# Layer 0's expert weights and routing weights made ready inside the sigmoid stage, value products in twos, and all rows of a head's group used in the softmax scores

### Which function is being tuned?

```python
# layer 0, attention: 16 heads of 8
Q, K, V = x_h * sign(bv_q), x_h * sign(bv_k), x_h * sign(bv_v)
scores = einsum('bqhd,bkhd->bhqk', Q, K) * SCALE
attn = where(causal, sigmoid(scores * 4.0), 0.0)
out = einsum('bhqk,bkhd->bqhd', attn, V)
# layer 0, experts: 32 of 64 rows, 4 chosen for each token, and a shared one of 128 rows
h = silu(xf @ w1e + b1e) * (xf @ w3e + b3e)
y = y + we[:, None] * (h @ w2e + b2e)
# layer 1, attention: 16 heads of 8, with a relative position term
att = softmax((einsum('bhqd,bhkd->bhqk', q, k) + att_pos) * attn_scale)
y = einsum('bhqk,bhkd->bqhd', att, v) @ Wproj.T
# layer 1, experts: 16 of 176 rows, 4 chosen for each token, and a shared one of 352 rows
```

### Which lines change?

1. Layer 0's expert weights (`Weights`) are held in tiles that live through both stages. In the sigmoid stage SyncE loads them in nine pieces of 768 columns into a staging tile, and VectorE splits them into the high and low parts, two steps after each half from the 17th of 32 on. The experts stage of layer 0 splits nothing; that of layer 1 is as before.
2. The steps of choosing the experts go two to a half. The routing weights are turned in eight pairs of tiles after halves 20 to 27, into the unused columns of the accumulator; VectorE saves them, SyncE stores them ahead of the last two pairs of heads and fetches the first four shares ahead of the last.
3. The sigmoid stage takes the key blocks of a half in a mixed order, and emits the value products of two slots together, every second slot; `LAG` goes from 3 to 4 and `KEPT` from 12 to 10 buffers.
4. The stages of attention no longer wait for their stores of y at their end; the experts stages wait for them before they load y.
5. In the softmax stage the score products contract over 31 rows instead of 24 (32 instead of 25 with the row of the maxima, which moves to row 31). The rows between hold zeros in q, by a memset ahead of the first loads, and ones in k.
6. In layer 1's experts the split of the projection's weights comes after chunk 7.

```diff
+class Weights:
+
+    def __init__(self, nc, ctx, layer, early, shared):
+        k, K = layer.index, len(layer.chunks)
+        self.layer, self.early, self.shared = layer, early, shared
+        self.inter = 64 if k == 0 else 176
...
+        if early:
+            self.hi = [tile(f"w{m}_hi", [P, early * P], F32R) for m in (1, 3, 2)]
+            self.lo = [tile(f"w{m}_lo", [P, early * P], F32R) for m in (1, 3, 2)]
+        if k == 0:
+            self.b1, self.b3, self.b2 = tile("b1", [P, K]), tile("b3", [P, K]), tile("b2", [P, D])
+        if shared:
+            self.share = tile("share", [P, SHARES, CH])
+        self.small, self.hi_ready, self.lo_ready = sem("small"), sem("hi_ready"), sem("lo_ready")
+        self.loaded = [sem(f"loaded{s}") for s in range(2)]
+        self.share_loaded = [sem(f"share_loaded{s}") for s in range(SHARES)]
...
+def weights_pieces(weights, step):
+    return [(m, a, min(a + step, weights.early * P)) for m in range(3) for a in range(0, weights.early * P, step)]
+
+
+def weights_loaded(weights, d, eng, stage, step):
+
+    k, slots = weights.layer.index, len(stage)
+    if k == 0:
+        eng.dma_start(weights.b1[:], d["b1"]).then_inc(weights.small, 16)
+        eng.dma_start(weights.b3[:], d["b3"]).then_inc(weights.small, 16)
+        eng.dma_start(weights.b2[0:weights.layer.E + 1, :], d["b2"]).then_inc(weights.small, 16)
+    yield
+    for i, (m, a, b) in enumerate(weights_pieces(weights, step)):
+        if i >= slots:
+            eng.wait_ge(weights.lo_ready, i - slots + 1)
+        to = stage[i % slots][:, 0:b - a]
+        if m == 2:
+            eng.dma_start(to.rearrange("p (c n) -> p c n", n=D),
+                          d[f"w2_{k}"][a:b].rearrange("(c p) n -> p c n", p=P)).then_inc(weights.loaded[i % slots], 16)
+        else:
+            eng.dma_start(to, d[f"w{2 * m + 1}_{k}"][:, a:b]).then_inc(weights.loaded[i % slots], 16)
+        yield
+
+
+def weights_split(weights, eng, stage, step):
+
+    slots = len(stage)
+    for i, (m, a, b) in enumerate(weights_pieces(weights, step)):
+        eng.wait_ge(weights.loaded[i % slots], 16 * (i // slots + 1))
+        eng.tensor_copy(weights.hi[m][:, a:b], stage[i % slots][:, 0:b - a]).then_inc(weights.hi_ready, 1)
+        yield
+        eng.wait_ge(weights.hi_ready, i + 1)
+        eng.tensor_tensor(weights.lo[m][:, a:b], stage[i % slots][:, 0:b - a], f32(weights.hi[m][:, a:b]),
+                          ALU.subtract).then_inc(weights.lo_ready, 1)
...
-    KEPT = 12
-    HELD, LAG = 9, 3
+    KEPT = 10
+    HELD, LAG = 9, 4
+    TURN, STEP = 20, 6 * P
+    UPPER, LOWER = (0, 7, 1, 6, 2, 5, 3, 4), (0, 3, 1, 2)
...
+        stage = [sb["yT"][:, i * STEP:(i + 1) * STEP] for i in range(2)]
...
+            return (pair, 1, UPPER[i]) if i < NB else (pair, 0, LOWER[i - NB])
...
+            loading = weights_loaded(weights, d, sp, stage, STEP)
             for pair in range(PAIRS):
+                if pair == PAIRS - 2:
+                    sp.wait_ge(router.cw_saved, NB)
+                    sp.dma_start(scr["cw"][0:router.layer.E + 1, :], sb["cwT"][0:router.layer.E + 1, :]).then_inc(router.cw_stored, 16)
+                if pair == PAIRS - 1:
+                    sp.wait_ge(router.cw_stored, 16)
+                    for n in range(SHARES):
+                        share_out(weights, scr, sp, weights.share, n)
+                for _ in range(3 if pair == 0 else 1 if pair >= 8 else 0):
+                    next(loading, None)
                 sp.wait_ge(y_saved, 2 * pair + 1)
                 for hd in range(2):
                     store(2 * pair, hd)
...
+                if pair >= 8:
+                    next(loading, None)
...
-            weights_stored(router, sb, scr, sp)
-            for s in range(2):
-                sp.wait_ge(y_stored[s], 64 * PAIRS)
...
+                    wait(pe, router.cw_saved, min(h - 1 - TURN, NB))
...
-                                            start=(kt == 0), stop=(kt == 4 * x + 2 * c + 1))
+                                            start=(kt == 0), stop=(kt == (4 if x else 1 + c)))
                 ins.then_inc(pv_done, 1)
+                if n + 1 == last_of(h) and 0 <= h - TURN < NB:
+                    turned(h)
+
+            def turned(h):
+                if h == TURN:
+                    pe.wait_ge(router.cw_ready, 1)
+                for i in range(2):
+                    ins = pe.transpose(acc[h % 2][0:router.layer.E + 1, QUARTER + i * P:QUARTER + (i + 1) * P],
+                                       router.cw[:, 2 * (h - TURN) + i, :], sb["const"][:, C_ID:C_ID + P])
+                ins.then_inc(router.cw_turned, 1)
 
             valued = 0
             for n in range(SLOTS + LAG):
                 if n < SLOTS:
                     scores(n)
-                if n >= HELD:
+                if n >= HELD and n % 2 == 1:
                     while valued <= n - LAG:
                         values(valued)
                         valued += 1
-            pe.wait_ge(sig_done, SLOTS)
-            weights_turned(router, sb, pe, banks)
...
...
-            choosing = choose(router, sb, dve, then, router.sc, NT)
+            choosing, splitting = choose(router, sb, dve, then, router.sc, NT), weights_split(weights, dve, stage, STEP)
             for h in range(2 * PAIRS):
                 dve.wait_ge(pv_done, last_of(h))
                 wait(dve, y_stored[h % 2], 64 * (h // 2))
+                if 0 <= h - TURN < NB:
+                    at = 2 * (h - TURN) * P
+                    dve.wait_ge(router.cw_turned, h - TURN + 1)
+                    dve.tensor_copy(sb["cwT"][0:router.layer.E + 1, at:at + 2 * P],
+                                    acc[h % 2][0:router.layer.E + 1, QUARTER:QUARTER + 2 * P]).then_inc(router.cw_saved, 1)
                 dve.tensor_copy(ys[:, h % 2, :], acc[h % 2][:, 0:QUARTER]).then_inc(y_saved, 1)
-                next(choosing, None)
-            for _ in choosing:
-                pass
...
-    MROW = K3
+    KEYROWS = 31
+    MROW = KEYROWS
...
+            sp.wait_ge(ones_ready, 3)
             for name, dst in (("q1h", qs), ("kah", ka), ("kbh", kb)):
...
-                sp.wait_ge(y_stored[s], 16 * 8 * PAIRS)
 
...
-                to = rows(pair, hd, K3)
+                to = rows(pair, hd, KEYROWS)
...
-                            to = rows(pair, hd, K3)
+                            to = rows(pair, hd, KEYROWS)
...
-                            to = rows(pair, hd, K3 + 1)
+                            to = rows(pair, hd, KEYROWS + 1)
...
+            dve.memset(f32(qs[:]), 0.0).then_inc(ones_ready, 1)
...
-        starts = [0, 1, *range(3, K, GRP), K]
+        starts = [*range(EARLY, K, GRP), K] if EARLY else [0, 1, *range(3, K, GRP), K]
         groups = list(zip(starts, starts[1:]))
-        raw = tile("raw", [P, 2, 3, GRP * P])
-        wide = K * P
-        w_hi = [tile(f"w{m}_hi", [P, wide], F32R) for m in (1, 3, 2)]
-        w_lo = [tile(f"w{m}_lo", [P, wide], F32R) for m in (1, 3, 2)]
-        share = tile("share", [P, WB, CH])
+        split_at = {(1 + GRP * g if EARLY else starts[g - 2]): g for g in range(0 if EARLY else 2, len(groups))}
+        load_at = {(1 + GRP * (g - 1) if EARLY else starts[g - 2]): g for g in range(2, len(groups))}
+        if EARLY < K:
+            raw = tile("raw", [P, 2, 3, GRP * P])
...
-                    sp.dma_start(share[a:b, n % WB, :], bass.AP(row.tensor, row.offset, [[0, b - a], [1, CH]])).then_inc(share_loaded[n % WB], 16)
-
-            load(0)
-            load(1)
-            for n in range(WB):
-                share_out(n)
+            if k == 0 and not EARLY:
+                next(weights_loaded(weights, d, sp, [raw], P))
+            for g in range(min(2, len(groups))):
+                load(g)
+            if not weights.shared:
+                for n in range(WB):
+                    share_out(weights, scr, sp, share, n)
+            if k == 1:
+                sp.dma_start(wp[:], d["wproj"]).then_inc(small, 16)
+            for s, n in enumerate(y_counts):
+                sp.wait_ge(y_stored[s], n)
             if k == 0:
...
                 pool.memset(ecol24[:], 0.0).then_inc(zeroed, 1)
-            split_lo(pool, 0)
-            split_lo(pool, 1)
+            if not EARLY:
+                split_lo(pool, 0)
...
-                then(dve.tensor_copy(wp_hi[:], wp[:]))
-                dve.tensor_tensor(wp_lo[:], wp[:], f32(wp_hi[:]), ALU.subtract).then_inc(att_ready, 1)
 
             def quotient(ti, part):
...
                 dve.tensor_tensor(hid[0:m, n % 2, :], u, w, ALU.mult).then_inc(hid_ready, 1)
+                if k == 1 and n == 7:
+                    dve.wait_ge(small, 16)
+                    then(dve.tensor_copy(wp_hi[:], wp[:]))
+                    dve.tensor_tensor(wp_lo[:], wp[:], f32(wp_hi[:]), ALU.subtract).then_inc(att_ready, 1)
                 if k == 1 and K - 8 <= c < K - 4:
...
-            sigmoid_attention(nc, d, sb, scr, router)
```

(89 more changed lines are left out.)

77 lines of the change are left out of this document (30 added, 47 removed).

### Where does the old version spend its time?

How to read it: one execution, slowest core, us unless ns; L and a number is a source line. 1 busy time by engine, 2 the same in 40 slices (tenths; PEclk the granted TensorE clock), 3 DMA queues, 4 the chain that set the end, 5 groups by cost and what they waited for, 6 DMA issues and landing times. The chain is left out here.

```text
span 1255.2 us, 22357 instructions
## 1 busy us (share of the span) xinstructions
PE 1065.5 (85%) x7844; PEld 648.8 (52%) x7844; DVE 739.5 (59%) x1644; ACT 747.6 (60%) x1121; POOL 551.5 (44%) x744
## 2 busy tenths in 40 slices
PE   2499999569999664999999999999999248999997
PEld 2333333247777452455455545545555136778785
DVE  6123221057877625678878787777773035776766
ACT  1378888355555312677777777777776145555553
POOL 1146565366555312133444344333223258656564
PEclk9999999779999855799999899999999679999999
DMA  5511110353365329688888788888770174434343
GB/s 148 201 51 43 41 45 20 99 158 116 116 181 183 111 95 303 196 248 241 241 238 239 221 248 228 248 232 254 222 217 8 51 219 144 112 116 123 116 122 94
DMA packets 148348, 197.42 MB, mean 157 GB/s; under 512 B 34553, under 2 KB 115546, under 8 KB 148186
## 3 DMA queue, kind: packets, MB, share of 16 engines
q1 hardware_dynamic: 127084, 184.98, 47.3%
q0 software_dynamic: 21152, 11.01, 5.2%
HBM read 123.00 MB, written 72.74 MB: 156 GB/s over the span
## 5 line engine op out<-in xcount | busy, mean ns | idle before, releaser
L873 ACT ACTIVATE a_probs<-a_duo 128x1024 f32<-128x1024 f32 x256 | 261.7, 1025 | 83.0 <-PE a_duo L806 82.1
L1277 POOL TENSOR_TENSOR f_hid_lo<-f_hid,f_hid_hi 128x512 fp32r<-128x512 f32 (+1 forms) x168 | 216.7, 1292 | 142.1 <-ACT f_hid_hi L1249 142.1
L720 POOL DMA_DIRECT2D scr_y1c<-a_y x256 | 126.7, 504 | 260.2 <-DVE a_y L900 247.9
L924 DVE TENSOR_REDUCE a_part<-a_duo 128x2 f32<-128x1024 f32 (+3 forms) x256 | 215.7, 855 | 16.2 <-PE a_duo L781 14.6
L917 DVE CUSTOM_DVE_ANT_0 a_band_sum<-a_duo,a_rel_raw 128x256 f32<-128x256 f32 (+2 forms) x320 | 131.4, 448 | 91.7 <-PE a_duo L781 64.7
L532 ACT ACTIVATE a_probs<-a_duo 128x1024 f32<-128x1024 f32 x192 | 147.8, 814 | 34.5 <-PE a_duo L490 32.9
L869 ACT ACTIVATE a_rel<-a_rel_ps 128x384 f32<-128x384 f32 x246 | 120.4, 489 | 58.5 <-PE a_rel_ps L768 45.0
L821 PE MATMUL a_acc_ps<-a_probs,a_v 128*32 128x256 f32 x2048 | 148.2, 397 | 0.1
L768 PE MATMUL a_rel_ps<-emb_all,a_q 24*128 24x384 f32 x247 | 114.6, 464 | 25.6 <-ACT a_rel L869 10.3
L1403 DVE TENSOR_TENSOR f_hid<-f_u,f_share 128x512 f32<-128x512 f32 (+1 forms) x168 | 116.3, 692 | 29.1 <-POOL f_hid_lo L1277 7.4
L479 POOL TENSOR_TENSOR a_probs<-a_probs,const 128x256 f32<-128x256 f32 x128 | 95.3, 765 | 85.2 <-ACT a_probs L532 85.1
(11 more groups left out here) (210 smaller groups left out, 1945.4 us busy)
## 6 DMA issues: line engine op xcount, KB each, us to landing
scr_rel<-a_rel SPq DMA_DIRECT2D x128, 384.0 KB, 3.6
a_rel_raw<-scr_rel SPq DMA_DIRECT2D x128, 384.0 KB, 4.4
f_share<-scr_cw SPq DMA_DIRECT2D x144, 128.0 KB, 3.0
f_share<-scr_cw SPq DMA_DIRECT2D x44, 256.0 KB, 3.2
f_raw<-in_w SPq DMA_DIRECT2D x33, 192.0 KB, 3.4
scr_y1c<-a_y POOLq DMA_DIRECT2D x256, 8.0 KB, 3.6
f_share<-scr_cw SPq DMA_DIRECT2D x20, 192.0 KB, 2.9
f_share<-scr_cw SPq DMA_DIRECT2D x16, 224.0 KB, 3.0
```

The costliest lines, as they stand in the source:

```text
L720: pool.dma_start(scr["y1c"][w, b, head, :, at:at + QUARTER], ys[32 * (2 * hd + c) + HD * w:32 * (2 * hd + c) + HD * (w + 1), h % 2, :]).th ...
L873: act.activation(probs[:, n % KEPT, :], bank_pair("t", n)[:], ACT.Exp, scale=SCALE).then_inc(exp_done, 1)
L924: ins = dve.tensor_reduce(part[:, h % 2, x, :, j % 4], both[:, :, lo * P:hi * P], AX.X, ALU.max, negate=True)
L1277: pool.tensor_tensor(hid_lo[0:m, n % 4, :], hid[0:m, n % 2, :], f32(hid_hi[0:m, n % 4, :]), ALU.subtract).then_inc(lo_ready, 1)
```

### What were the times without the change?

| | us |
|---|---|
| median of 3 runs (1256.82 to 1257.79) | 1256.85 |
| the profiled execution's own time | 1257.0 |
| its span in the trace | 1255.2 |
| PE busy | 1065.5 (85%) |
| DVE busy | 739.5 (59%) |
| ACT busy | 747.6 (60%) |
| POOL busy | 551.5 (44%) |

### Faster or slower?

Change in run time: -4.8%.

| | before | after |
|---|---|---|
| median of the runs, us | 1257.32 (1256.82 to 1259.44) | 1195.66 (1194.37 to 1204.87) |
| ratio, with its 95% interval | | 0.9522 (0.9473 to 0.9572) |
| span of the profiled execution, us | 1255.2 | 1192.6 |

The account below looks back on a forecast made before the run. The prediction took TensorE to limit the sigmoid stage, with ScalarE soon the limit. Its terms summed as 1256.9 - 11 - 25 - 2 + 1 = 1220, then 1218 us with an allowance for the clock; range 1203 to 1236 us.

Parts of the forecast that it names:

- The sigmoid stage: Sigmoid stage: TensorE limits; two slots' values together halve shape switches, ScalarE's share rises from 86% to about 92%, saving 11 us.
- The passage: Sigmoid stage to layer 0's experts, 230 to 270 us: 31 us lost to weights, loads and splits, 6 left, 25 saved.
- The strongest way to the other side: Sigmoid stage: value bursts and VectorE's splits starve ScalarE, stage 43 us longer, whole about 1275 us; chance of slower 0.04.
- The end of the softmax stage: End of the softmax stage: it no longer waits for its last stores, 2 us saved.
- The memset of q: Start of the softmax stage: one more memset ahead of its first loads costs 1 us.
- The rows of a head: Softmax stage matmuls: 31 or 32 rows instead of 24 or 25 have the same columns, so no change expected.

### Why the forecast had the direction right and the size wrong

The forecast was 1218 us in a range of 1203 to 1236; the kernel takes 1195.66 us. The main cause of the gain is two things of nearly the same size; the interval of the changed kernel's ratio, 0.9473 to 0.9572, is 6 us to either side. Loading and splitting layer 0's expert weights during the sigmoid stage is worth 22 to 26 us: with that alone put back the kernel took 1221.58 us, and in the traces 21.6 us of it lay between the last value product of the sigmoid stage and the last product of the experts. Emitting the sigmoid stage's value products for two slots at once is worth 22 to 24 us: with that alone put back it took 1219.7 us. The other 12 to 18 of the 61.7 us are shared by parts that no run took alone or whose time the runs don't settle: the early routing weights and shares, the later waits for the stores, and the softmax stage.

In the profiled executions the kernel gained 62.6 us where the forecast's terms add up to 37. Of the 25.6 us between them 9.7 are in the sigmoid stage, 6.9 in the passage to layer 0's experts and in these experts, 7.5 inside the softmax stage and 3.4 at its end, less 1.3 at its start and 0.6 elsewhere.

**The sigmoid stage: right cause, term mis-sized. This is the step that failed.** The forecast said that TensorE is the limit, that blocks of two slots halve the changes between the tile shapes of scores and values, and that ScalarE would become the limit soon, at 147.8 us of its own work and a share of 92%; it counted 11 us for this. The stage fell by 20.7 us, from 176.8 to 156.1. The mechanism is as told: with one slot at a time the stage took 179.6 us, with a lag of 4 as well 179.1, and with the old order of key blocks but the twos 156.6. The forecast's share was close, too: in 100 to 140 us ScalarE was busy 93% (37.29 of 40). The fixed 147.8 us was the mistake. The changed kernel has the same 192 sigmoids in 139.7 us of busy time, although each takes 830 ns in the mean instead of 814, since the records of sigmoids that follow one another directly overlap, and time that two of them cover counts once: 192 x 0.814 - 147.8 = 8.5 us of overlap before, 192 x 0.830 - 139.7 = 19.7 after. Twelve of them filled 8.88 us without a gap, (12 x 0.83 - 8.88) / 11 = 0.10 us of overlap at each seam. A busy sum taken where the engine often pauses is no floor. With both numbers as measured the forecast's own sum comes out: its 173 us of stage, with ScalarE busy for 0.862 of the time before and 0.932 after, and 139.7 us in place of 147.8, are 173 x 0.862 / 0.932 x 139.7 / 147.8 = 151 us, 22 less. The Trainium skill, page "ScalarE: Activation LUTs", section "What ACT_TABLE_LOAD costs", says that back-to-back activations overlap by about 93 ns; the trace agrees, with its 0.10 us. The changes between the blocks, which the forecast named and didn't size, came to 23.5 us for the 182 that the twos save (365 against 183), 0.26 us for a change to the other kind and back, some of it spent in TensorE and ScalarE waiting for each other. The Trainium skill, page "TensorEngine Tiling (Array Packing)", section "Key Properties", says that changing the tiling mode, and not only the tile, drains TensorE. The runs agree in direction; they don't part the drain from the waits.

**The passage: right up to 270 us, but ended too early.** The forecast took the stretch of 230 to 270 us and 40 expert products, found 31 us lost and left 6, so 25 saved. From the last value product to the fortieth expert product was 40.7 us before (229.7 to 270.4) and 14.1 after (209.2 to 223.3), 26.6 us saved. But before the change the splits went on beside the chunks: of the 17.6 us of GpSimd's low parts, which the forecast put into the lost 31, only 9.3 lie in 230 to 270 us and 8.3 in 270 to 300. In these 30 us TensorE issued 111 products, where the changed kernel issues 129 in the 30 us from 230 to 260. That and the rest of the stage gave 5.3 us more, 31.9 in all. The clock was part of it, not beside it: in the trace it was low for 30.7 us (13.65 and 17.07) in the passage before, for 3.4 us after. What share of the 31.9 us the clock alone has is not taken apart.

**The strongest way to the other side did not come.** It was that bursts of values and VectorE's splits would starve ScalarE, and the sigmoid stage grow by a quarter. ScalarE waited 12.5 us for scores in 60 to 200 us, half of the 24.7 with one slot at a time, and with the splits taken out of the stage it took 157.2 us, no less than with them.

**The end of the softmax stage: 2 us forecast, 5.4 measured.** The 5.4 us are those from the last value product to the next stage's first expert product, 25.6 before and 20.2 after; the time from the store of the routing weights to the next stage's first load went from 17.1 to 12.3 us. No run took this part alone, so that the moved wait is the cause is read from the traces.

**The memset of q: 1 us forecast, 2.3 measured.** It stands on VectorE ahead of the memset of kb, which starts 2.14 us later for it. With this memset and the 31 rows put into the kernel before, the same stretch, from the end of layer 0's experts to the first value product, was 90.3 us instead of 88.1.

**The rows of a head: 0 forecast, 7.5 us in the trace, their cause open.** The forecast argued that a product's time goes by its columns and not its rows. That holds for one product: the median score product in the trace takes 490 ns with 24 rows and with 31. It left the clock out. Before, the clock rose 7 us after the first value product of the stage and fell twice inside it for 6.8 us each; in the changed kernel it was full from 1.9 us before the first value product to the end of the stage. With 24 rows put back the clock stayed at the lower level for 63 us after the first value product in the profiled run. Six traces with 31 rows had the stage at 453.9 to 458.3 us, two with 24 rows at 461.4 and 476.5. Against that, 31 rows put into the kernel before went with a mean granted clock of 0.929 in place of 0.921 (12 and 16 runs, whose ranges overlap) but moved its time by a ratio of 0.9984 (0.9961 to 1.0008), which is no change that can be measured; and 24 rows put back into the changed kernel gave 1200.13, 1208.61, 1216.60 and 1221.29 us against its 1194.37 to 1204.87, with intervals of the ratio that overlap. So the rows seem to bear on the clock, but what they are worth in time no run shows: how much of the 61.7 us is theirs stays open.

### What carries over to other kernels?

Where products of two tile shapes alternate on TensorE, count the blocks and not only the products: joining the products of two slots took 22 to 24 us off 192 slots here. Work that the next stage needs first (here the loads and splits of weights) belongs into the stage before, on an engine that has the time for it; VectorE was a quarter busy here. A busy sum is a lower bound of a stage only if it comes from a stretch without pauses, and the loss at a stage's start has to be followed to where the pace is full again, not to a round window.

### What did the runs show of the hardware that was not expected?

- On TensorE a change from score blocks (24 rows to 128 columns) to value blocks (128 rows to 32 columns) and back cost 0.26 us, waits included: 23.5 us for 182 changes.
- The records of sigmoids that follow one another directly overlap, by about 0.10 us: 192 of them are 147.8 us busy with many pauses and 139.7 with few, at a mean of 814 and 830 ns.
- TensorE stayed at the lower of its two levels, 1.2 GHz, for 44 us in which it was busy for 43.13 us, with score products over 24 and 25 rows; with 31 and 32 rows in the same program it was at 2.4 GHz there, busy for 41.57. The Trainium skill, page "TensorE: Matmul & The Clock Gate", section "What's actually happening", says that the clock is set by how busy TensorE has been recently. A busy share of 98% in the profile did not go with the full clock here; in part the share is high because products take longer at the lower clock, 266 in these 44 us against 423. Each side is one profiled execution.
